# Sedenion product, first 128 channels: three products for two outputs of two neighbouring inputs

## The edit

For groups 1 to 7, tiles 0 and 1 are made together. Of each pair of inputs, one product of a weight with the inputs' sum or difference is shared by both outputs, and each output gets one product more, of a sum or difference of two weights with one input. The tails stay as they were, one product for each output. GpSimd makes the sums and differences of inputs (`xsum`) and of weights (`wsum`) in the head. Two banks hold six parts: shared, y and v, each with a plus and a minus; ScalarE copies three of them out in two operations, and VectorE joins them in three. Group 0 and tile 2 are computed as before.

```diff
@@ buffers and counts
-        neg, ypre, ym = sb("neg", [P, 3, WT]), sb("ypre", [P, 3, WT]), sb("ym", [P, 3, WT])
+        neg, ypre, ym = sb("neg", [P, 4, WT]), sb("ypre", [P, 3, WT]), sb("ym", [P, 3, WT])
+
+        wsum, xsum, shared_part = sb("wsum", [P, 2, NK // 2, P]), sb("xsum", [P, 2, NK // 2, WT]), sb("shared_part", [P, WT])
@@ GpSimd, head
+            def sums(g):
+                pool.wait_ge(xm_set.sem, xm_set.after(head, f"{g}"))
+                for i, op in enumerate((ALU.add, ALU.subtract)):
+                    nc.gpsimd.tensor_tensor(xsum[:, i, g], xm[:, 2 * g], xm[:, 2 * g + 1], op)
+                    last = nc.gpsimd.tensor_tensor(wsum[:, i, g], wmm[:, 2 * g + 1], wmm[:, 2 * g], op)
+                last.then_inc(sums_set.sem, 1)
...
                 if given(group_at(t, NORM)):
                     turn_sign(group_at(t, NORM))
+                    sums(group_at(t, NORM))
@@ TensorE
+            def main_terms(g):
+                plus = {"shared": (0, 0), "y": (1, 1), "v": (1, 2)}
+                less = {"shared": (0, 1), "y": (0, 2), "v": (1, 0)}
+                k = 2 * g
+                for p in pairs:
+                    j = (2 * p) ^ k
+                    r, q = sign[2 * p][k], sign[2 * p + 1][k]
+                    t, u = sign[2 * p][k + 1], sign[2 * p + 1][k + 1]
+                    yield p, (plus if r > 0 else less)["shared"], wmm[:, j, :], xsum[:, int(r * u < 0), p, :]
+                    yield p, (plus if q > 0 else less)["y"], wsum[:, int(q * u > 0), j // 2, :], xm[:, 2 * p + 1, :]
+                    yield p, (plus if t > 0 else less)["v"], wsum[:, int(t * r > 0), j // 2, :], xm[:, 2 * p, :]
+                    for what, h in (("y", 0), ("v", 1)):
+                        a, b = sign[2 * p][k + h], sign[2 * p + 1][k + h]
+                        yield p, (plus if a > 0 else less)[what], wkt[:, (2 * p) ^ (k + h), :], (tpp if a * b > 0 else tpm)[:, p, :]
+
+            def mains(g, some=pairs):
+                if 0 in some:
+                    if g == 1:
+                        pe.wait_ge(sums_set.sem, sums_set.after(head, f"{NG - 1}"))
+                    for t in (0, 1) if g == 1 else (0,):
+                        pe.wait_ge(ypre_set.sem, ypre_set.after(step_of_windows(g - 1), f"{g - 1}.{t}"))
...
@@ TensorE, the loop over groups
                 if m == 0:
-                    window(g, 0)
+                    mains(g, pairs[:4])
                     proj(m)
-                    window(g, 1, pairs[:2])
+                    mains(g, pairs[4:5])
                     turn_sums(m)
-                    window(g, 1, pairs[2:])
+                    mains(g, pairs[5:])
                 else:
                     proj(m)
-                    window(g, 0)
+                    mains(g, pairs[:4])
                     turn_sums(m)
-                    window(g, 1)
+                    mains(g, pairs[4:])
                 back(f"M{m}")
                 window(g, 2)
@@ ScalarE
+            def negative_mains(g):
+                act.wait_ge(wdone.sem, wdone.after(step_of_windows(g), f"{g}.0"))
+                act.wait_ge(ypre_set.sem, ypre_set.after(step_of_windows(g - 1), f"{g - 1}.2"))
+                nc.scalar.activation(neg[:, 0:2, :].rearrange("p a w -> p (a w)"), wps[:, 0, WT:3 * WT], ACT.Copy)
+                nc.scalar.activation(neg[:, 2, :], wps[:, 1, 0:WT], ACT.Copy).then_inc(neg_set.sem, 1)
...
-                if given(g):
-                    negative(g, 0)
                 take_turn(f"M{m}")
                 if given(g):
-                    negative(g, 1)
+                    negative_mains(g)
@@ VectorE
+            def add_mains(g):
+                dve.wait_ge(neg_set.sem, neg_set.after(step_of_windows(g), f"{g}.0"))
+                dve.wait_ge(ym_set.sem, ym_set.after(step_of_windows(g - 1), f"{g - 1}"))
+                nc.vector.tensor_tensor(shared_part[:], wps[:, 0, 0:WT], neg[:, 0, :], ALU.subtract).then_inc(part_set.sem, 1)
+                dve.wait_ge(part_set.sem, part_set.after(rest, f"{g}"))
+                nc.vector.tensor_tensor(ypre[:, 0:2, :], shared_part[:].unsqueeze(1).broadcast_to([P, 2, WT]), neg[:, 1:3, :],
+                                        ALU.subtract).then_inc(rest_set.sem, 1)
+                dve.wait_ge(rest_set.sem, rest_set.after(rest, f"{g}"))
+                both = ypre[:, 0:2, :].rearrange("p a w -> p (a w)")
+                nc.vector.tensor_tensor(both, wps[:, 1, WT:3 * WT], both, ALU.add).then_inc(ypre_set.sem, 1)
...
                 normalise(f"M{m}")
                 if given(g):
-                    subtract(g, 1)
+                    add_mains(g)
```

More of the change, by code:

```diff
@@ L1190, in of_windows @@
             return Count(sem(name), when, [(e, "H" if e[0] == "0" else "E", 1) for e in events])
-        wtile = [f"{g}.{t}" for g in gs for t in range(3)]
+        wtile = [f"{g}.{t}" for g in gs for t in ((0, 1, 2) if g == "0" else (0, 2))]
         wdone, neg_set, ypre_set = of_windows("wdone", wtile), of_windows("neg_set", wtile), of_windows("ypre_set", wtile)
         ym_set = of_windows("ym_set", gs)
+        sums_set = count("sums_set", "H", gs)
+        part_set, rest_set = (count(name, "E", gs[1:]) for name in ("part_set", "rest_set"))
         x2_set, xa_set, xs_set = count("x2_set", "E", ab(gs)), count("xa_set", "E", ab(gs)), count("xs_set", "E", ab(gs))
@@ L1347, in window @@
                         last = nc.tensor.matmul(wps[:, t, bass.ts(int(minus), WT)], w, x, start=(e == 0), stop=(e == len(todo) - 1))
+                if pairs[-1] in some:
+                    last.then_inc(wdone.sem, 1)
+            def main_terms(g):
[18 more added lines that the diff above has]
+                        pe.wait_ge(ypre_set.sem, ypre_set.after(step_of_windows(g - 1), f"{g - 1}.{t}"))
+                todo = list(main_terms(g))
+                banks = [at[0] for _, at, _, _ in todo]
+                for e, (p, (b, third), w, x) in enumerate(todo):
+                    if p in some:
+                        last = nc.tensor.matmul(wps[:, b, bass.ts(third, WT)], w, x, start=(b not in banks[:e]), stop=(b not in banks[e + 1:]))
                 if pairs[-1] in some:
@@ L1454, in negative @@
                 act.wait_ge(wdone.sem, wdone.after(step_of_windows(g), f"{g}.{t}"))
-                if t == 0 and g:
-                    act.wait_ge(ypre_set.sem, ypre_set.after(step_of_windows(g - 1), f"{g - 1}.2"))
-                nc.scalar.activation(neg[:, t, :], wps[:, t, WT:2 * WT], ACT.Copy).then_inc(neg_set.sem, 1)
+                nc.scalar.activation(neg[:, 3 if g else t, :], wps[:, t, WT:2 * WT], ACT.Copy).then_inc(neg_set.sem, 1)
+            def negative_mains(g):
[3 more added lines that the diff above has]
+                nc.scalar.activation(neg[:, 2, :], wps[:, 1, 0:WT], ACT.Copy).then_inc(neg_set.sem, 1)
             def gelu_windows(g):
@@ L1572, in subtract @@
                 dve.wait_ge(neg_set.sem, neg_set.after(step_of_windows(g), f"{g}.{t}"))
-                if t == 0 and g:
-                    dve.wait_ge(ym_set.sem, ym_set.after(step_of_windows(g - 1), f"{g - 1}"))
-                nc.vector.tensor_tensor(ypre[:, t, :], wps[:, t, 0:WT], neg[:, t, :], ALU.subtract).then_inc(ypre_set.sem, 1)
+                nc.vector.tensor_tensor(ypre[:, t, :], wps[:, t, 0:WT], neg[:, 3 if g else t, :], ALU.subtract).then_inc(ypre_set.sem, 1)
+            def add_mains(g):
[8 more added lines that the diff above has]
+                nc.vector.tensor_tensor(both, wps[:, 1, WT:3 * WT], both, ALU.add).then_inc(ypre_set.sem, 1)
             def take_proj(m):
@@ L1620, in _ @@
                     take_proj(m)
-                if given(g):
-                    subtract(g, 0)
                 if m < END:
```

## The computation

```python
SED_TABLE = jnp.asarray(_sedenion_table(16))     # entries 0, 1 and -1

def sedenion_full_weight(w_sed):                 # w_sed: 16 x 192 x 192
    wf = jnp.einsum('ijk,jde->idke', SED_TABLE, w_sed)
    return wf.reshape(16 * d, 16 * w_sed.shape[2])

xn = layer_norm(x, norm1_g, norm1_b)
xw = get_window(xn)                              # 4x4 windows: 16 positions x 192 channels
xw = xw @ sedenion_full_weight(w_sed)
y = gelu(reverse_window(xw)) @ proj_w + proj_b
x = x + y
hbr = gelu(layer_norm(x, norm2_g, norm2_b) @ fc1_w + fc1_b) @ fc2_w + fc2_b
x = x + hbr
```

## Baseline

| what | value |
|---|---|
| time, median of 3 runs | 750.06 us (749.51 to 750.12) |
| the profiled execution's own time | 746.56 us |
| its span, slowest of 8 cores | 744.7 us (cores 733.1 to 744.7) |
| TensorE busy | 635.8 us (85%) |
| VectorE busy | 520.6 us (70%) |
| GpSimd busy | 412.0 us (55%) |
| ScalarE busy | 389.6 us (52%) |
| chain that ended last: `wps` products, L1347 | 19% of the span |
| chain that ended last: GpSimd's `tpm`, L1275 | 1% of the span |

### One profiled run, no edit

How to read it: one execution, slowest core, us unless ns; L and a number is a source line. 1 busy time by engine, 2 the same in 40 slices (tenths; PEclk the granted TensorE clock), 3 DMA queues, 4 the chain that set the end, 5 groups by cost and what they waited for, 6 DMA issues and landing times. The chain is left out here.

```text
span 744.7 us, 10801 instructions; the slowest of 8 cores (733.1 to 744.7 us)
## 1 busy us (share of the span) xinstructions
PE 635.8 (85%) x3872; PEld 533.1 (72%) x3872; DVE 520.6 (70%) x826; ACT 389.6 (52%) x761; POOL 412.0 (55%) x287
## 2 busy tenths in 40 slices
PE   8978879779967978896675678779999999999998
PEld 5767458457845865593455565569999999999997
DVE  6189899999999999998799995386233333342434
ACT  2367665786687778666855754345133123132243
POOL 1069879889987999898699893385000000000000
PEclk9999899999999999999867678889999999999999
DMA  8144323322332333247523310300000000000000
GB/s 173 12 126 111 96 90 111 87 91 85 108 94 88 95 103 92 72 116 184 152 77 112 88 43 1 95 1 1 2 13 1 13 13 1 13 14 1 13 1 25
DMA packets 38693, 48.67 MB, mean 65 GB/s; under 512 B 7152, under 2 KB 37872, under 8 KB 38384
## 3 DMA queue, kind: packets, MB, share of 16 engines
q1 hardware_dynamic: 35520, 44.36, 21.8%
q10 hardware_dynamic: 3120, 3.62, 1.7%
HBM read 45.90 MB, written 2.06 MB: 64 GB/s over the span
## 5 line engine op out<-in xcount | busy, mean ns | idle before, releaser
L867 POOL TENSOR_TENSOR drive<-du,brow 128x1152 f32<-128x1152 f32 x95 | 252.1, 2655 | 38.8 <-DVE du L960 38.8
L949 DVE TENSOR_TENSOR_SCAN hst<-far,carry,drive 128x384 f32<-128x384 f32 x160 | 155.2, 1001 | 7.2 <-ACT far L686 7.1
L686 ACT ACTIVATE far<-delta,aneg 128x384 f32<-128x384 f32 x192 | 110.7, 585 | 70.8 <-DVE hst L949 63.1
L472 PE MATMUL gather<-ident,prod 128*128 128x128 f32 x864 | 125.1, 296 | 21.8 <-ACT gather L686 21.4
L472 PEld LDWEIGHTS gather<-ident,prod 128*128 128x128 f32 x864 | 111.2, 154 | 31.5 <-issue 28.3
L1347 PE MATMUL wps<-xm,weights 128*128 128x144 f32 x768 | 129.1, 291 | 1.0 <-POOL tpm L1275 0.8
L842 POOL TENSOR_TENSOR prod<-hst,crow 128x384 f32<-128x384 f32 x96 | 98.2, 1023 | 41.1 <-DVE hst L949 23.9
L1251 POOL TENSOR_SCALAR trs<-tmv 96x3 f32<-96x3 f32 x16 | 4.0, 253 | 205.7 <-DVE tmv L1561 205.1
L1347 PEld LDWEIGHTS wps<-xm,weights 128*128 128x128 f32 x768 | 108.0, 192 | 3.8 <-POOL tpm L1275 1.7
L467 PE MATMUL cps<-low,pick_r 128*128 128x384 f32 x96 | 48.1, 501 | 56.4 <-DVE prod L939 51.8
L939 DVE TENSOR_TENSOR prod<-hst,cps 128x768 f32<-128x768 f32 x96 | 89.1, 928 | 3.0 <-DVE hst L949 3.0
(11 more groups left out here) (212 smaller groups left out, 1143.3 us busy)
## 6 DMA issues: line engine op xcount, KB each, us to landing
brow<-rows_dram SPq DMA_DIRECT2D x96, 192.0 KB, 3.0
crow<-crows_dram SPq DMA_DIRECT2D x96, 192.0 KB, 3.2
out_dram<-x_a SPq DMA_DIRECT2D x8, 144.0 KB, 1.8
weights<-wmm_dram ACTq DMA_DIRECT2D x1, 1024.0 KB, 8.8
weights<-wkt_dram ACTq DMA_DIRECT2D x1, 1024.0 KB, 11.7
x_a<-x_dram SPq DMA_DIRECT2D x1, 936.0 KB, 8.1
out_dram<-x_b SPq DMA_DIRECT2D x8, 72.0 KB, 2.0
weights<-wmt_dram ACTq DMA_DIRECT2D x1, 512.0 KB, 13.4
```

The lines of the kernel that those rows point to most:

```text
L472: return nc.tensor.matmul(gather_flat[:, bass.ts(b, P)], src[:, b % ND, bass.ts(b // ND, P)], ident[:], is_transpose=True, start=(s == "ud ...
L686: nc.scalar.activation(decay[m], delta[:, par, m, :], ACT.Exp, scale=aneg[:, m, s:s + 1]).then_inc(decayed.sem, 1)
L867: nc.gpsimd.tensor_tensor(drive[:, t % RING], du[:], brow[:, t % RING, :].unsqueeze(1).broadcast_to([P, ND, TC]), ALU.mult).then_inc(drive ...
L949: nc.vector.tensor_tensor_scan(hst[:, s % RING, m, :], decay[m], drive[:, s % RING, m, :], carry[:, s, m:m + 1] if n.off else 0.0, ALU.mul ...
```

## Timing with the edit

The edit saved 0.74% of the run time.

The changed kernel takes 744.35 us (743.9 to 744.53, 4 runs) against 750.09 us (749.51 to 750.18): ratio 0.9926, 95% interval 0.991 to 0.9942. It is 5.7 us faster: the predicted direction and inside the range of 741 to 756 us, though the forecast itself was about 2 us, to 748.0.

The account below looks back on a forecast made before the run. Layer 1's later stretch was taken as bound by TensorE, its earlier one as set by GpSimd after the change. Saving 13.7 us and adding 12 gave about -2 us: 748.0 us, range 741 to 756.

Parts of the forecast that it names:

- The saving among the products: Layer 1 from group 1 on: 56 fewer products at 0.245 us each, 13.7 us, all on the path.
- the 20 products ahead of those transposes: Layer 1 groups: 20 products ahead of the transposes back still cover VectorE's normalisation; no time added.
- The longer evacuation: Layer 1 groups: three VectorE operations instead of two, with some 20 us of other products behind, cost nothing.
- The cost in the head: Layer 1, 483 to 519 us: new GpSimd work of 18.5 us, idle time used first; mains start about 12 us later.
- GpSimd's idle time of 6.7 us: Ahead of the sign turns in layer 1's earlier stretch: 6.7 us idle, used up first by GpSimd's new operations.
- The risk: Earlier stretch: GpSimd operations take 0.8 us, TensorE's clock drops; mains some 19 us later, kernel 755 us; slower overall 0.33.
- The lower clock: Earlier stretch: TensorE, waiting for GpSimd's small operations, is granted the lower clock for a while; part of the 755 us case.
- idle time is used first: Head, two operations per pair: GpSimd's 6.5 to 7 us idle fills first; head only 1 to 2 us longer.

## Review

### Why the prediction was nearly right, and where it was off

The main cause of the measured 5.7 us is a difference of two terms, each measured alone. Layer 1 has a head, in which the eight pairs of inputs arrive one after another, and a rest, the groups behind it. With the three products per pair but without GpSimd's sums and differences, the kernel took 736.6 us, 13.1 us less, and the rest fell from 225.3 to 212.2 us. With the sums and differences alone it took 1.14% more, and the head was 7.6 us longer, 52.0 against 44.4 us. Together they give -5.5 us. The forecast was 13.7 less 12, about -2 us (its own terms give -1.7), so the gain came out nearly three times as large as forecast: the direction and the wide range held, the size did not.

**The saving among the products (predicted 13.7 us on the path, measured 13.1).** Right. TensorE was busy 222 of 226 us there before, at granted clock 1.00, and a product of two instructions passes every 0.245 us; 56 fewer of them is 13.7 us. From the second group on, the period of a group fell from 29.29 to 27.32 us, all of it. The missing 0.6 us is in the first group: from the third copy-out of group 0 to the Gelu of the next group it took 26.00 us before and 24.65 after, instead of 24.04. The trace shows two new waits of TensorE of 0.25 us each there: the first products now need two PSUM banks of group 0 evacuated and not one (VectorE's second subtraction ends at 530.44, they start at 530.59 instead of 530.35 us), and the transposes back reach VectorE's normalisation, which ends at 543.79 us, a quarter of a microsecond early. In the later groups the 20 products ahead of those transposes covered it, as was forecast.

**The longer evacuation, the copying of the sums out of PSUM (predicted free).** Right: the period of the later groups, which holds the three VectorE operations in place of two, fell by all of the eight products.

**The cost in the head (predicted about 12 us, measured 7.6).** The forecast took four GpSimd operations per pair, 18.5 us in all, less GpSimd's idle time of 6.7 us. Its mechanism was right, the size was off: this is the term that was mis-sized, and it is why the kernel ended at 744.35 us and not at 748.0. GpSimd did come to set this stretch; from its first sign turn to its last it had no wait left for another engine. The estimate of its new work was close too: 18.5 us, against 19.3 in the trace. The step that failed is that all of this was put in series ahead of the first products of group 1, less only the idle time. On the slowest cores GpSimd went from the start of its first sign turn to the end of its last in 34.8 us after, 27.2 before, 7.6 us more. Made up from the trace:

- The 28 sums and differences ahead of the last turn take 17.4 us. The last four (1.8 us) come behind it, while TensorE still works on that turn's products for 2.4 us. They cost nothing.
- 6.5 us of idle time ahead of the turns go away. This was forecast.
- The turns take 10.5 us and not 13.3. The prediction left them at their old length. A likely reason is that part of a long turn is time in which VectorE, whose operations in the head are the same 100, holds GpSimd up, and that some of this time now falls on the new operations and is not paid a second time. The cores of the changed kernel bear it out: turns and sums take 11.9 and 16.5 us on core 1, 10.5 and 17.4 on core 5, 9.1 and 18.3 on core 7, so that what one gains the other mostly loses. No run isolates it, and the turns of the kernel before differ between cores too, from 11.8 to 13.3 us.
- That leaves 17.4 - 6.5 - 2.8 = 8.1 us. The records of adjoining operations overlap by 1.0 us in all, and short gaps add 0.5 us, which gives the 7.6.

**The risk (small GpSimd operations of 0.8 us beside VectorE, and a lower clock).** It was the right thing to fear and only partly came. Undisturbed, an operation took 0.45 to 0.49 us, and 0.8 to 1.2 us beside certain VectorE work, 0.60 us on average. The worst place was the last but one pair, where eight VectorE operations on the MLP weights made one sign turn and four sums take 7.0 us. With those eight moved behind the evacuation of group 0 the same five took 2.3 us, the head was 3.6 us shorter, and the kernel took 740.6 us, ratio 0.9863. The same move in the kernel before shortened the head by 1.2 us only, since GpSimd had waits there to lose the time in. So nearly a third of the 7.6 us, 2.4 us, is the meeting of the new work with VectorE's weight work, and the remaining 5.2 us the new work without it. The lower clock came near the end of the head on five of the eight cores, and lengthened the head on two of them, by 1.6 and 1.8 us; the rows are further down, with what was not expected.

Half of the new work fits the same account. With two operations per pair instead of four the head was 47.6 us, 3.2 us above the old one, where "idle time is used first" had given 1 to 2 us: 8.2 us of new operations, 5.3 of them in idle time, and sign turns 0.6 us longer.

The Trainium skill has a rule on this, page "SBUF — State Buffer", section "Who interferes with whom": VectorE and GpSimd share one pair of SBUF ports, VectorE's casts and `tensor_scalar` can hold the pair for a whole instruction, and a VectorE instruction with two SBUF inputs contends with a GpSimd instruction that reads SBUF. The traces here agree: a turn that takes 0.38 to 0.49 us undisturbed took 2.82 us across four back-to-back casts and ended 0.25 us after the last of them (its record starts 0.8 us ahead of the first, which leaves open which was issued first), and during the four subtractions that followed (two SBUF inputs) both sides were longer, GpSimd's operations 1.2 instead of 0.5 us and VectorE's 1.23 and 1.20 instead of 0.94 us. That the port is the cause no run here shows by itself; that VectorE's eight operations are, the moved ones show.

### What to carry to other kernels

Work given to an idle engine is paid where that engine comes to set the pace: add up its busy time per step of the pipeline against the step's length, credit the idle time it has, and leave out what comes behind its last result that anyone waits for. Where its operations have very different lengths in the trace for one shape, look at what the neighbour engine runs at that moment, and ask whether that can stand elsewhere; moving one call behind the evacuation took the changed kernel from 744.35 to 740.58 us. And when a part of the program that was not touched moves by several microseconds between executions, compare the stretch behind it from its own start, on all cores.

### What the runs showed of the hardware that was not expected

- A VectorE and a GpSimd stream that both read two operands from SBUF were both slower side by side: VectorE's 768-column subtractions went from 0.94 to 1.2 us and GpSimd's 144-column ones from 0.48 to 1.2 us.
- The granted clock of TensorE can differ between cores that do the same. In the changed kernel the head took 53.5 and 53.7 us on cores 1 and 3, and 52.0 on the six others. Busy time by stretch (the granted clock is the third figure from the end) on core 1, and then on core 2:

```profile
519.00:523.00 4.00, 2.40 (x14) 2.40 (x15) 1.18 (x3) 0.51 (x2) 3.28 (x7) 0.85 0.00 0
523.00:527.00 4.00, 4.00 (x25) 4.00 (x25) 0.62 (x2) 2.21 (x4) 0.00 (x0) 0.72 0.00 0
```

```profile
519.00:523.00 4.00, 2.23 (x18) 2.23 (x18) 1.48 (x4) 0.58 (x2) 3.45 (x7) 1.00 0.00 0
523.00:527.00 4.00, 3.92 (x32) 3.74 (x32) 0.48 (x2) 2.14 (x3) 0.00 (x0) 1.00 0.02 4
```

On both cores TensorE had just waited 2.06 us for the last sign turn. The means of 0.85 and 0.72 are stretches in which core 1 went for a while at the lower of its two levels, 1.2 GHz; core 2 kept 2.4 GHz. On cores 0, 5 and 6 the clock fell one pair earlier, behind a wait of 1.21 us. This is core 5:

```profile
523.50:527.00 3.50, 3.49 (x15) 3.50 (x16) 3.50 (x4) 0.02 (x1) 3.50 (x4) 0.51 0.00 0
```

There it cost nothing: the slower products filled time in which TensorE would have waited for GpSimd's last turn, and that wait was 0.4 us instead of 2.06. Why one core fell and its neighbour did not, the runs do not tell. Waiting longer for GpSimd in the head thus had a second price, 1.6 and 1.8 us on two cores of eight here and 1.7 us on one of eight with the sums alone (53.7 us). Where the weight work was moved away, no core fell near the end of the head.
